# Mixture of experts, second product: one wide matmul for the two weight parts instead of two narrow ones

## What was changed

The two parts of the second weights are put side by side in one tile. The high part of the gelu's results is loaded once as stationary operand for both weight parts, with 512 columns; the low part is loaded for the high weight part, with 256 columns. So an image takes 8 matmuls of 512 columns and 8 of 256. The high-by-low sums now lie in the second half of the PSUM bank, and VectorE adds that half in a further instruction; the semaphore that gives the bank back to TensorE counts two steps for each image.

```diff
-        w2 = [m.sb(f"w2_part{i}", [P, FB, C], F32R) for i in range(2)]
+        w2_both = m.sb("w2_parts", [P, FB, 2, C], F32R)
+        w2 = [w2_both[:, :, i, :] for i in range(2)]
@@ TensorE, second product
                     if past(e, 1) or g * G + i >= 2:
-                        pe.wait_ge(s.out_step, G * n + i - 1)
+                        pe.wait_ge(s.out_step, 2 * (G * n + i - 1))
                     for f in range(FB):
-                        for j, (a, c) in enumerate(TERMS):
-                            mm = pe.matmul(out_ps[:, i % 2, 0:C], h1[g % 2][a][:, f, i * P:(i + 1) * P], w2[c][:, f, :],
-                                           start=(f == 0 and j == 0), stop=(f == FB - 1 and j == len(TERMS) - 1))
+                        pe.matmul(out_ps[:, i % 2, :], h1[g % 2][0][:, f, i * P:(i + 1) * P],
+                                  w2_both[:, f, :, :].rearrange("p a c -> p (a c)"), start=(f == 0), stop=False)
+                        mm = pe.matmul(out_ps[:, i % 2, 0:C], h1[g % 2][1][:, f, i * P:(i + 1) * P], w2[0][:, f, :],
+                                       start=False, stop=(f == FB - 1))
                     mm.then_inc(s.f2_done, 1)
@@ VectorE, outputs
                     nc.vector.tensor_tensor(part[:, i % 2, :], out_ps[:, i % 2, 0:C],
                                             b2[slot][:, :], ALU.add).then_inc(s.out_step, 1)
-                    dve.wait_ge(s.out_step, G * n + i + 1)
+                    dve.wait_ge(s.out_step, 2 * (G * n + i) + 1)
+                    nc.vector.tensor_tensor(part[:, i % 2, :], out_ps[:, i % 2, C:2 * C], part[:, i % 2, :],
+                                            ALU.add).then_inc(s.out_step, 1)
+                    dve.wait_ge(s.out_step, 2 * (G * n + i + 1))
                     nc.vector.tensor_scalar(out[g % 2][:, i, :], part[:, i % 2, :], weight[slot][:, G * g + i:G * g + i + 1],
                                             None, ALU.mult).then_inc(s.out_ready, 1)
```

## What the kernel has to compute

```python
logits = jnp.einsum('bsh,eh->bse', x, Wg)
Sm = jnp.swapaxes(jax.nn.softmax(logits, axis=-1), 1, 2)
G, I = jax.lax.top_k(Sm, K)                       # K = 128 tokens of each image, for each of E = 8 experts
ex = jnp.take_along_axis(x[:, None, :, :], I[..., None], axis=2)
h1 = jax.nn.gelu(jnp.einsum('bekh,ehf->bekf', ex, W1) + b1[None, :, None, :])     # F = 1024
out = jnp.einsum('bekf,efh->bekh', h1, W2) + b2[None, :, None, :]                 # the second product, H = 256
out = G[..., None] * out
new_x = jnp.zeros_like(x).at[jnp.arange(b)[:, None, None], I].add(out)
```

## The kernel as it stood

| what | value |
| --- | --- |
| time, median of 3 | 2070.9 us (2070.19 to 2075.18) |
| profiled execution | 2076.89 us, its span 2075.2 us |
| busy share of the span: TensorE matmuls, weight loads | 90%, 63% |
| busy share: VectorE, ScalarE, GpSimd | 62%, 48%, 40% |
| chain that ended last: matmuls of line 1447 (second product), of line 1431 (first product) | 15%, 15% |
| second product, line 1447 | 3072 matmuls |

### Profiler output for the unedited kernel

One profiled execution on the slowest core, in us unless ns is written; L12 is line 12 of the kernel. 1 busy time (PEld: TensorE's weight loads), 2 busy tenths in 40 slices (PEclk: granted clock), 3 DMA queues, 4 the chain that ended last, 5 costly groups with the idle time before them and its releaser, 6 DMA issues. The chain is left out here.

```text
span 2075.2 us, 33837 instructions
## 1 busy us (share of the span) xinstructions
PE 1869.8 (90%) x12215; PEld 1299.7 (63%) x12215; DVE 1295.3 (62%) x4064; ACT 986.5 (48%) x1714; POOL 835.5 (40%) x1169
## 2 busy tenths in 40 slices
PE   6999999968999999999999933999999999999996
PEld 3667776652444444444444422888888898889985
DVE  3565666638878877888888656454555555555553
ACT  1455544433556555556556612454445544454430
POOL 2455555553333333333333302344445444444421
PEclk9999999977999999999999976999999999999997
DMA  2266666673454454445444213242333333332356
GB/s 67 92 214 216 215 212 209 203 263 104 113 146 133 122 136 122 133 113 144 133 124 132 74 41 112 33 90 42 84 67 71 65 62 69 67 89 42 46 159 213
DMA packets 181694, 247.40 MB, mean 119 GB/s; under 512 B 29197, under 2 KB 144406, under 8 KB 175383
## 3 DMA queue, kind: packets, MB, share of 16 engines
q1 hardware_dynamic: 155604, 210.74, 33.2%
q0 software_dynamic: 24576, 33.57, 9.9%
q10 hardware_dynamic: 1348, 0.93, 0.1%
HBM read 127.20 MB, written 117.44 MB: 118 GB/s over the span
## 5 line engine op out<-in xcount | busy, mean ns | idle before, releaser
L1076 DVE CUSTOM_DVE_ANT_0 sums_seen<-s_ps,future 128x512 bf16<-128x512 f32 (+3 forms) x1024 | 446.5, 485 | 113.6 <-PE s_ps L906 111.0
L1054 ACT ACTIVATE prob<-s_ps 128x512 f32<-128x512 f32 x640 | 363.0, 599 | 292.5 <-PE s_ps L922 287.8
L1218 POOL TENSOR_SCALAR_AFFINE_SELECT prob<-prob 128x256 f32<-128x256 f32 (+1 forms) x640 | 231.7, 363 | 452.8 <-ACT prob L1054 442.8
L1447 PE MATMUL out_ps<-w_part,h_part 128*128 128x256 f32 x3072 | 365.7, 280 | 10.9 <-DVE out_part L1592 10.9
L1431 PE MATMUL h_ps<-exT_part,w_part 128*128 128x512 f32 x1536 | 363.4, 396 | 7.0 <-DVE exT_part L1547 7.0
L1447 PEld LDWEIGHTS out_ps<-w_part,h_part 128*128 128x128 f32 x3072 | 358.1, 189 | 12.5 <-DVE out_part L1592 12.5
L1391 POOL DMA_INDIRECT acc<-out,rows x128 | 201.9, 1577 | 404.5 <-DVE out L1595 394.5
L1431 PEld LDWEIGHTS h_ps<-exT_part,w_part 128*128 128x128 f32 x1536 | 289.5, 190 | 69.8 <-DVE exT_part L1547 7.6
L1492 ACT ACTIVATE h_raw<-h_ps,b 128x512 f32<-128x512 f32 x256 | 176.3, 688 | 311.2 <-issue 202.2
L906 PE MATMUL s_ps<-k_stack,q_stack 96*128 96x512 bf16 (+3 forms) x1024 | 261.4, 318 | 61.4 <-DVE mx L1076 47.3
L1571 DVE TENSOR_TENSOR h_part<-h_raw,h_part 128x512 fp32r<-128x512 f32 x256 | 177.2, 692 | 197.7 <-ACT h_part L1492 197.7
(11 more groups left out here) (182 smaller groups left out, 2304.4 us busy)
## 6 DMA issues: line engine op xcount, KB each, us to landing
qk_dram<-qk_parts SPq DMA_DIRECT2D x64, 384.0 KB, 3.4
q_stack<-qk_dram SPq DMA_DIRECT2D x32, 768.0 KB, 6.3
k_stack<-qk_dram SPq DMA_DIRECT2D x32, 768.0 KB, 8.8
qk_dram<-qk_parts SPq DMA_DIRECT2D x64, 256.0 KB, 3.4
v_dram<-v_out SPq DMA_DIRECT2D x16, 1024.0 KB, 5.8
v<-v_dram SPq DMA_DIRECT2D x16, 1024.0 KB, 5.7
w_raw<-in_W SPq DMA_DIRECT2D x16, 1024.0 KB, 5.9
x_in<-in_x SPq DMA_DIRECT2D x16, 512.0 KB, 6.8
```

The lines of the kernel that those rows point to most:

```text
L1054: nc.scalar.activation(prob[:, j % SLOTS, f, :], s2_ps[:, (j * FILLS + f) % 2, :], ACT.Exp, scale=DK ** -0.5).then_inc(s.e_done, 1)
L1076: last = nc.vector.tensor_tensor_reduce(spare[2 * x + n][:, 0:size], s1_ps[:, x, col:col + size], keep.future[:, N - size:N], 1.0, MASKED, ...
L1218: nc.gpsimd.affine_select(out=block, in_=block, compare_op=ALU.is_ge, fill=0.0, base=0, pattern=[[0, len(cols)], [1, P]][2 - len(block.sha ...
L1447: mm = pe.matmul(out_ps[:, i % 2, 0:C], h1[g % 2][a][:, f, i * P:(i + 1) * P], w2[c][:, f, :], start=(f == 0 and j == 0), stop=(f == FB - ...
```

## Forecast, written ahead of the run

TensorE was taken as the bound: 5 us more for its matmuls, 3 us for longer waits on VectorE and 0.4 us for the last output, about 8 us in sum, take 2070.9 to 2078 us, range 2066 to 2085.

## Measured

Slower: a run takes 0.63% more time than it did.

| | before | changed |
| --- | --- | --- |
| median, measured side by side (4 runs each) | 2071.68 us | 2086.16 us |
| lowest to highest | 2070.19 to 2075.18 | 2082.50 to 2087.17 |
| ratio to before, 95% interval | | 1.0063 [1.0047, 1.0079] |
| second product, matmuls | 3072 narrow | 1024 wide, 1024 narrow |
| busy share of the span: TensorE matmuls, weight loads, VectorE | 90%, 63%, 62% | 90%, 61%, 65% |

The change made the kernel slower by 0.63%, 13 us of 2071.68 by the ratio. The median lies 1.2 us above the end of the range that was given; by the ratio, the 2070.9 us from which the prediction set out become 2083.9 us, inside it. The spans of the two profiled executions, 2075.2 and 2080.8 us, are only 5.6 us apart: that of before, an execution of 2076.89 us, was longer than any of its four runs above, and that of the changed kernel was the shortest of its four.

A forecast was written before the change was run, and what follows sets the result against it.

The forecast's parts named there:

- VectorE's further addition: One more VectorE addition per image, 0.42 us, hidden in VectorE's slack in most groups since out_ps has two buffers.
- Nothing to be won from the weight loads: Second product on TensorE: narrow matmuls' weight loads already hidden; two narrow cost 228.8 ns, no more than a wide one.
- The 7 ns a matmul: Second product on TensorE: 7 ns per matmul is all that merging narrow matmuls could save.
- the later return of the PSUM bank: Once an expert TensorE already waits for VectorE; release one addition later, about 0.45 us in each of seven groups, 3 us.
- the last output: At the kernel's end, the further addition delays the last output by 0.4 us.
- The price of the pair: Second product: 32 x (233.5 + 114.4) = 11.13 us a group instead of 10.98, 5 us more over 32 groups.
- the wide one's price: A wide matmul in the second product costs 233.5 ns, as read from the first product's 48 matmuls.
- The prediction's case for a faster kernel: Second product: wide matmuls at about 218 ns, 0.35 us less a group, near 2063 us; faster by over 0.3%: chance 0.14.

## Afterwards

### Why the prediction was right on the way and short on the size

**The main cause.** In the changed kernel a wide matmul (512 columns) and a narrow one (256 columns) of the second product in turns start 235 and 118 ns apart, 353 ns for the pair. The three narrow ones that they replace took 3 x 113.4 = 340 ns in most groups of the kernel before. With the start of the group that is 11.39 us in each group of four images; the kernel before took 10.98 us in 17 groups and 11.39 us in 5, 11.07 us on the mean (groups at the full clock without a wait inside). So the second product lost 0.31 us a group, 10 us over 32 groups, and the first product gave 1 us back, as none of its groups went at its slower pace any more (5 of 29 before). The runs agree: with VectorE's further addition alone, and the matmuls of before, the kernel was slower by 0.19% [0.08%, 0.29%], about 4 us; the whole change costs 0.63% [0.47%, 0.79%], 13 us. By this difference the matmuls cost about 9 us and VectorE's part about 4.

**Nothing to be won from the weight loads: right.** The prediction said that the weight loads of the narrow matmuls are hidden and that two narrow ones cost no more than one wide. The trace of the changed kernel bears it out: a third of the loads is gone (3072 to 2048), and TensorE became slower. Two narrow ones take 227 to 229 ns in most groups, a wide one alone in this place 233.5 ns (measured with the narrow ones left out, and 233 ns with all wide ones of an image ahead of its narrow ones). The 7 ns a matmul that the prediction left as the most to be merged away stand in no row.

**VectorE's further addition: right.** The prediction gave 3 us for the later return of the PSUM bank in one group of each expert, and 0.4 us for the last output. With the addition alone the seven waits grew by 0.46 us each, where 0.45 had been forecast, and the run by about 4 us. In the changed kernel the same waits grew by only 0.27 us each: its first two images take 0.2 us longer (half of 11.39 instead of 10.98 us), so TensorE itself comes later to the wait.

**The price of the pair: the step that failed.** The prediction added 233.5 ns for a wide matmul and 114.4 ns for a narrow one, 348 ns, and so 11.13 us a group and 5 us in all. Both were read from one group of the kernel before, in which the first product went at the slower of its two paces and the second at the faster of its own; and both were taken to stay in turns. Measured were 235 and 118 ns, and 11.39 us a group: 0.26 us more than forecast, 8 us over 32 groups. About 3 us of that was in the kernel before as well, as its groups took 11.07 us on the mean and not 10.98; the other 5 us are what lies between the 8 us that were forecast and the 13 us measured. With all wide matmuls of an image first and then all narrow ones, the narrow ones were back at 114 ns, the group took 11.18 us, which is the forecast price within 0.05 us, and the kernel was slower than before by 0.28% [0.17%, 0.40%] only, about 6 us. So, by the two ratios, the turns cost about 7 of the 13 us.

**Luck in the wide one's price.** The wide matmuls of the second product do go 233.5 ns apart when they are alone, but the prediction took that figure from a first product, and 24 of the 29 first products in that trace go at 229 ns. From one of these the sum would have been 32 x (229 + 114.4) = 10.99 us a group, no loss from the matmuls, and about 2074 us. That a loss from the matmuls was forecast at all hung on the group that was read.

**The prediction's case for a faster kernel: wrong.** It asked for wide matmuls at 218 ns, a figure that stands in no row, and for 2063 us. No run showed wide ones of this type under 225 ns, or under 228 ns on the mean of a group.

**What the turns do.** It is not a price for each change of width: two wide and two narrow at a time, with four times as many changes as all wide first, gave the same 11.18 us a group, and in both the narrow ones behind the wide ones were at 113 to 114 ns again from the second one on. Yet with a single wide matmul and 22 narrow ones in an image, the wide one turned the pace of the narrow ones from 113 to 118 ns each time that it met the faster one (15 times in the 22 groups at the full clock without a wait) and turned the slower one back in only 3 of the 51 places where it met that; the next first product mostly went at its slower pace as well (233.4 instead of 229 ns in 27 of 29 groups), and that kernel, with nearly the matmuls of before, was slower by 0.57% [0.39%, 0.74%]. So a pace can be carried from one matmul to the next, but not always: behind the turns of the changed kernel the first product went at 229 ns in all 29 groups.

Nor is a wide matmul the only thing that goes with the slower pace. In the three traces without wide ones in the second product (the kernel before, the one with the addition alone, and one with narrow matmuls only, in both halves of the bank), 14 of 19 groups had the slower pace in their first two images where the second of the eight transposes ahead started about 165 ns after the first, and 7 of 68 where it started 130 ns after it or sooner, mostly 109 (groups from 1300 to 1985 us). No run changed that start by itself, so this is a regularity and not a shown cause. What sets the pace is not settled: neither a trace nor a run here shows it. It isn't the granted clock, which was 1.00 at both paces, nor VectorE's further reads of PSUM, with which 15 of 23 groups kept 10.98 us.

The Trainium skill, "TensorE: Matmul & The Clock Gate", section "Back-to-back issue gap", gives the spacing of single, isolated matmuls at the full clock as the columns over 2.4 GHz and 2.5 ns more, as against streams of weight loads and matmuls, in which both set it. An estimate by that formula is 109 ns for a narrow and 216 ns for a wide one, 325 ns for the pair and 328 for three narrow ones, so nearly no change. The traces here differ from it: 113.4 or 118 ns and 229 to 235 ns, and these decide.

### What to carry to other kernels

Merging two matmuls that share a stationary operand saves a weight load, and here that was worth no time: compare the starts of two narrow ones with those of one wide one (227 against 233 ns here), not the counts of instructions. Read the pace of a matmul from several groups of the trace before it is put into a sum, as one group may go at another pace than its neighbours, and price a new mixture of widths by a run of that mixture. A further VectorE step ahead of the return of a PSUM bank was hidden in most groups here and, with the matmuls unchanged, cost its full length (0.46 us for a 0.42 us addition) in each group in which TensorE already waited for that bank.

### What the runs showed of the hardware that was not expected

The same matmuls, at the same granted clock of 1.00, go at two paces: 113.4 or 118 ns for 256 columns, 229 or 233.4 ns for 512. A pace can hold over a whole group; a single wide matmul among narrow ones turned the faster pace into the slower 15 times of 15 and the slower into the faster 3 times of 51, and in the traces without wide ones in the second product the slower pace mostly followed transposes whose start had been held up (14 of 19 such groups, 7 of 68 others). Wide and narrow in turns held 235 and 118 ns in all 23 groups without a wait inside.
